# The last batch's block transposes move from behind the reciprocal to between the maxima and the subtraction

## The diff under test

In each group of the last image that has a block transpose due, VectorE now issues it right behind the three maxima, ahead of the subtraction and the reciprocal, and waits there for the blocks' DMA; before, it issued it behind the reciprocal. In these groups no statistics are due, so the slot between the maxima and the subtraction held nothing. No instruction is added or dropped.

```diff
                 largest(g)
+                for n, i in block_due(g):
+                    turn_blocks(n, i)
                 for p, group in due[:1]:
                     pair_stats(b + 1, p, group)
                 shift(g)
...
                     reciprocal(g - RECIP_LAG)
                 for p, group in due[1:]:
                     pair_stats(b + 1, p, group)
-                for n, i in block_due(g):
-                    turn_blocks(n, i)
                 if b + 1 < B:
```

## What the kernel has to compute

```python
def _L0_conv_ref(X, pattern, Wq, bq, Wk, bk):
    pat_k = pattern @ Wk.T + bk
    qry = jnp.einsum('bnld,ed->bnle', X, Wq) + bq
    weight = jnp.einsum('kd,bnld->bnlk', pat_k, qry) / temperature   # sqrt(128)
    weight = jax.nn.softmax(weight, axis=3)
    return jnp.einsum('bnlk,kd->bnld', weight, pattern)

x = x + _L0_conv_ref(_gn(x), pattern, Wq, bq, Wk, bk)    # x: (8, 200, 288, 128) float32
```

## The kernel as it stood

| what | before |
|---|---|
| median of 3 runs | 2502.88 us (2498.77 to 2503.91) |
| profiled execution, its time and its span | 2502.25 us, 2500.4 us |
| TensorE matmul busy | 2392.3 us, 96% |
| VectorE busy | 2245.6 us, 90% |
| ScalarE busy | 2055.3 us, 82% |
| GpSimd busy | 1227.3 us, 49% |
| granted TensorE clock, mean | 0.999 |

### Its profile

The page is one execution under the profiler, slowest core; times in us unless marked ns, Lnnn a source line. Parts: engine busy times, 40 slices in busy tenths (PEclk is TensorE's granted clock), DMA queues, the critical chain, the costliest instruction groups (busy, mean ns, idle before and its releaser), DMA issues.

```text
span 2500.4 us, 72305 instructions
## 1 busy us (share of the span) xinstructions
PE 2392.3 (96%) x21465; PEld 2386.7 (95%) x21465; DVE 2245.6 (90%) x11027; ACT 2055.3 (82%) x5932; POOL 1227.3 (49%) x1241
## 2 busy tenths in 40 slices
PE   0499999999999999999999999999999999999998
PEld 0399999999999999999999999999999999999998
DVE  6799998999989998899989999899998999989887
ACT  0288888888888888888888888888888888887777
POOL 0145545555555545555455545555455545555555
PEclk9999999999999999999999999999999999999999
DMA  9868886788867888688885888768886788567994
GB/s 387 335 232 304 280 307 248 251 303 290 305 220 270 305 293 286 220 286 298 296 290 211 293 302 299 264 232 291 299 304 243 245 297 287 206 193 206 261 264 161
DMA packets 269838, 679.07 MB, mean 272 GB/s; under 512 B 125712, under 2 KB 126096, under 8 KB 269456
## 3 DMA queue, kind: packets, MB, share of 16 engines
q1 hardware_dynamic: 211136, 438.29, 54.1%
q10 hardware_dynamic: 58320, 236.15, 24.4%
HBM read 438.44 MB, written 235.93 MB: 270 GB/s over the span
## 4 chain that ended last, share of the span: by engine, by line
PE 89%; DMA 5%; SPq 3%; DVE 2%; issue 1%; ACT 0%; POOLq 0%; POOL 0%; DVEq 0%; ACTq 0%
PE logit_ps L566 30%; PE mix_ps L581 30%; PE turn_ps L574 15%; PE xT_ps L542 14%; DMA slab<-in_x_dram 3%; SPq L250 2%; DMA out_dram<-x_sb 1%; SPq L194 1%; DVE stats L369 1%; DVE logit_ps L415 0%; ACT y_sb L323 0%; DVE slab L440 0%; SPq L204 0%; DVE rsum L431 0%; DVE top L415 0%
## 5 line engine op out<-in xcount | busy, mean ns | idle before, releaser
L301 POOL TENSOR_TENSOR x_sb<-x_sb,y_sb 128x384 f32<-128x384 f32 x960 | 962.6, 1003 | 905.4 <-ACT y_sb L323 904.8
L323 ACT ACTIVATE y_sb<-mix_ps,rsum 128x128 f32<-128x128 f32 x3600 | 1059.1, 365 | 89.8 <-DVE rsum L431 55.0
L415 DVE CUSTOM_DVE_ANT_0 logit_ps<-logit_ps,bias_sb 128x128 f32<-128x128 f32 x3600 | 949.7, 319 | 171.6 <-PE logit_ps L566 153.1
L581 PE MATMUL mix_ps<-pat_aug,prob_sb 128*128 128x129 f32 x7200 | 1001.9, 275 | 3.0 <-ACT prob_sb L330 3.0
L566 PE MATMUL logit_ps<-M_sb,xT_sb 128*128 128x128 f32 x6786 | 945.9, 276 | 2.2 <-DVE shift_sb L422 2.2
L581 PEld LDWEIGHTS mix_ps<-pat_aug,prob_sb 128*128 128x128 f32 x7200 | 898.3, 192 | 5.3 <-ACT y_sb L323 4.4
L566 PEld LDWEIGHTS logit_ps<-M_sb,xT_sb 128*128 128x128 f32 x6786 | 848.7, 192 | 2.7 <-DVE shift_sb L422 2.4
L316 ACT ACTIVATE xT_sb<-xT_ps 128x384 f32<-128x384 f32 x1131 | 555.1, 491 | 342.5 <-PE xT_ps L542 320.8
L422 DVE TENSOR_TENSOR shift_sb<-logit_ps,top 128x384 f32<-128x384 f32 x1200 | 653.7, 545 | 27.8
L369 DVE BATCH_NORM_STATS2 stats<-slab 128x6 f32<-128x360 f32 x1280 | 659.6, 525 | 6.0 <-DMA slab<-in_x_dram 6.0
L330 ACT ACTIVATE prob_sb<-turn_ps 128x384 f32<-128x384 f32 x1200 | 599.3, 499 | 4.7 <-PE turn_ps L574 4.7
(11 more groups left out here) (46 smaller groups left out, 220.4 us busy)
## 6 DMA issues: line engine op xcount, KB each, us to landing
slab<-in_x_dram SPq DMA_DIRECT2D x400, 576.0 KB, 6.5
x_sb<-in_x_dram SPq DMA_DIRECT2D x320, 576.0 KB, 5.1
out_dram<-x_sb ACTq DMA_DIRECT2D x320, 576.0 KB, 4.8
out_dram<-slab ACTq DMA_DIRECT2D x80, 576.0 KB, 3.1
slab<-in_x_dram SPq DMA_DIRECT2D x92, 144.0 KB, 5.4
Wk_sb<-in_L_conv_Wk_dram ACTq DMA_DIRECT2D x1, 64.0 KB, 4.3
pat_aug<-in_L_conv_pattern_dram ACTq DMA_DIRECT2D x1, 64.0 KB, 5.4
Wq_sb<-in_L_conv_Wq_dram ACTq DMA_DIRECT2D x1, 64.0 KB, 7.1
```

Of the source, the lines that this page charges most:

```text
L301: pool.tensor_tensor(group_columns(g), group_columns(g), y_sb[:, g % RING, :], ALU.add).then_inc(added, 1)
L323: last = act.activation(tile(y_sb, g % RING, t), tile(mix_ps, g % BANKS, t, C, W1), ACT.Copy, scale=rsum[:, g % RING, t:t + 1])
L415: last = dve.tensor_tensor_reduce(own, own, bias_sb[:, :], 1.0, LOWEST, ALU.add, ALU.max, top[:, g % RING, t:t + 1])
L581: last = pe.matmul(tile(mix_ps, g % BANKS, t, W1, W1), tile(prob_sb, g % RING, t), pat_aug[:, :], start=True, stop=True)
```

## A guess before measuring

TensorE was taken as the limit where the change acts, with VectorE having slack. Some 4 us of loss from nine DMA waits, less 1 to 2 us of recovery, gave 2505 us, with a range of 2499 to 2512.

## Measured

| what | before | with the change |
|---|---|---|
| median | 2500.52 us (22 runs, 2496.93 to 2503.91) | 2507.88 us (22 runs, 2502.36 to 2511.22) |
| profiled execution's span | 2500.4 us | 2505.5 us |

Here the kernel before ran again, together with the change; that is why its median differs from the first one.

A forecast was written before the change was run, and what follows sets the result against it.

The forecast's parts named there:

- A moved wait: Last image: the blocks' DMA wait now delays the same group's subtraction; TensorE stalls about 1.7 us instead of 0.9.
- The loss per wait: VectorE's nine waits for the blocks' DMA: 0.3 to 1 us each, 3 to 9 us in all, taken as some 4.
- recovery: VectorE's hidden gaps let it catch up faster after a stall, giving back 1 to 2 us.
- a change within 0.2%: Kernel time staying within 0.2% of before: chance 0.62, against 0.10 for faster and 0.28 for slower.
- 17 us less of VectorE's time: 69 transposes, each hiding the gap behind the last maximum, spare up to 17 us of VectorE, almost none on the path.
- The gaps were hidden as described: VectorE stands still 0.25 us, start to start, between last maximum and subtraction; a transpose put there hides that gap.
- The bound on the gain: Last image: 21 missing matmuls are about 2.3 us; even a perfectly fed TensorE would gain only some 5 us.
- the way to the other side: DMAs land early enough that VectorE seldom waits; TensorE at full pace, near 2499 us; faster by over 0.2%: 0.10.

## Looking back

### Why the direction was right, and what was mis-sized

**The cause.** The kernel became slower, 2507.9 us against 2500.5 and in a repeat 2506.4 against 2502.0, because VectorE now waits for the blocks' DMA ahead of a subtraction on which TensorE depends, and no longer behind it. Moving that wait alone gave a ratio of 1.0013 (1.0004 to 1.0022). Moving only the two transposes of each chunk that don't wait cost nothing: 0.9999 (0.9991 to 1.0008). With the DMAs issued two chunks earlier into three buffers, so that no wait was left, the new order took 2493.7 us and the old one 2492.8 us: the loss is gone but for 0.9 us, within the spread of the runs.

**A moved wait, told correctly.** The prediction said that the next subtraction was late before and that the same group's is late now, and that a stall of 0.9 us would be about 1.7 us for the same landing. The traces bear out the step. After the blocks land, TensorE starts again 2.03 us later in the old order (2362.47 to 2364.50) and 1.07 us later in the new one (2228.38 to 2229.45): 0.96 us sooner. But the product that it must start is one group earlier, and a group is 15 or 18 matmuls, 1.7 to 2.0 us at 0.11 us each. The blocks are therefore needed 0.7 to 1.0 us sooner. In both orders TensorE's stall is the wait less about 1 us: 1.88 gave 0.89 and 1.66 gave 0.67 before, 2.47 gave 1.45 and 2.18 gave 1.15 after. Asking sooner makes the waits longer: in the four profiles with the wait ahead of the subtraction the mean wait was 1.2 to 1.5 us, in the two with it behind the reciprocal 0.8 and 1.05 us (early blocks left out). What is added comes out as a stall where the wait is longer than about 1 us.

**The loss per wait was near, the sum too low.** Forecast were some 4 us of loss, less 1 to 2 us of recovery, so 2505 us. The medians differ by 7.4 us in one comparison and by 4.3 us in another (ratios 1.0025 and 1.0017), so a net loss of 2 to 3 us was too little. That the time itself came within 3 us of the forecast is partly luck: in the first comparison the kernel before stood at 2500.5 us, 2.4 us below the median that the forecast started from. The forecast also gave a change within 0.2% the larger chance, 0.62, and slower by more than that 0.28; the two ratios lie on either side of that bound. In the two traces TensorE's recorded standstill on the subtraction and the exponential grew from 4.7 to 7.5 us, in the last image: 2.8 us, near the forecast's net 2 to 3 us. The forecast charged every one of nine waits with 0.3 to 1 us; stalls on the subtraction stood behind four of ten waits before and five of ten after, since the shorter waits cost TensorE nothing. What came on top in that profile, 5.1 us in all, is mostly the next point. One pair of profiles does not carry this split far: a second profile of the change, of its fastest run in the repeat, had only 4.2 us of such standstill, no fall of the clock and a span of 2498.9 us. The medians show the loss; how it is divided in a typical run stays open.

**A term that was missing: the clock.** In the profile of the change the granted clock fell to 0.50 behind the stall of 1.45 us at 2228 us, and about 1.6 us were lost. A stall of 1.44 us at 2459 us in the same run brought no such fall, and in the kernel before's trace no stall in the last image did. With the wait alone moved, a stall of 1.86 us was followed by such a fall too. The page "TensorE: Matmul & The Clock Gate" of the Trainium skill, section "HAM oscillation — how this bites in real kernels", describes waits for DMA, of some 3 to 5 us in its example, that put TensorE back to its low clock; this trace agrees only in part, as its fall to 0.50 came behind a stall of 1.45 us, shorter than those. The clock isn't the main cause: among runs with the same mean clock of 0.999 the change averaged 2505.8 us in nine runs and 2506.8 us in seven more, the kernel before 2502.0 us in 21 and 2502.2 us in 11. This comparison is coarse, as the clock is rounded to 0.001, and 1.6 us are 0.0006 of the span; the 21 runs and the nine did not run side by side. How much of the loss is the clock's isn't settled: in the first comparison 12 of the change's 22 runs show 0.998, with 2508.1 us on average, and the kernel before's have no clock on record; in the repeat two of 11 runs of the change and two of 15 of the kernel before show 0.998 or less.

**The recovery that didn't come.** The prediction expected 17 us less of VectorE's time, which is little on the path, and 1 to 2 us of faster recovery. The gaps were hidden as described, a subtraction starting only 0.25 us later behind a transpose of 0.57 us. But TensorE sets the pace: with early blocks it was busy for 50.00 of 50 us in either order. There VectorE's idle time ahead of the subtraction was 7.0 us less in the new order than in the old one and its wait for TensorE's logits 9.6 us more, and the time was no lower.

**The bound on the gain was wrong.** "A perfectly fed TensorE would gain some 5 us" was too small: with early blocks and the old order the kernel took 2492.8 us, 9.2 us below the kernel before. The error was to call the best window of the old trace, 448 matmuls in 50 us, the full pace. Without waits every such window held 452 or 453. Against a pace of 448 the stretch from 2190 to 2480 us of the kernel before, with 2552 matmuls, lacks 46, which are 5.2 us; against 453 it lacks 75, which are 8.3 us. It did no harm to the forecast, since the change lengthens the waits instead of taking them away; the way to the other side that it named, DMAs that land early enough in the new order to give 2499 us, came only with earlier issues, and then in either order.

**What stays open.** Whether the second and third transposes cost anything together with the first, by holding back the subtraction while VectorE catches up: the first alone gave 1.0011 (1.0002 to 1.0020), all three 1.0025 (1.0018 to 1.0031) and 1.0017 (1.0008 to 1.0025). The intervals overlap. Why one stall was followed by a fall of the clock and another was not is open as well. The third buffer and the earlier issue were changed together and not told apart.

### What to carry to other kernels

Filling a gap with an instruction moves everything that this instruction waits for into the gap. Before moving it, look in the list of waits for what it waits on, and ask which engine hangs on the instruction that would then stand behind it. If the filler waits for a DMA, bring the DMA forward first; and if another engine sets the pace, a hidden gap only comes back as a wait for that engine.

### What the runs showed of the hardware

On VectorE an instruction without a wait started together with the accumulator read in front of it (2462.34 for both), while the subtraction, which waits for the maxima, started 0.25 us behind that read. One independent transpose of 0.57 us, put into that gap, moved the subtraction by only another 0.25 us. And two stalls of nearly the same length, 1.45 and 1.44 us in one execution, were followed by a fall of the granted clock to 0.50 in one case and not in the other; with the wait alone moved, a stall of 1.86 us was followed by one.
